# Attention 0: row groups of the array and paired banks for the score maxima, 128-row matmuls for the probabilities

### Which function is being tuned?

```python
# H, L = 16, 64; DH = 8, DHE = 4; t = 2048
q_lat = (x @ Wq_down).reshape(b, t, H, L)      # k_lat, v_lat alike
q_c = einsum('bthl,ld->bhtd', q_lat, Wq_up_c)  # q_e, k_c, k_e alike
v = einsum('bthl,ld->bhtd', v_lat, Wv_up)
q = concatenate([q_c, _apply_rope(q_e, cos, sin)], axis=-1)
k = concatenate([k_c, _apply_rope(k_e, cos, sin)], axis=-1)
scores = einsum('bhqd,bhkd->bhqk', q, k) * (1 / sqrt(DH))
scores = where(causal[None, None], scores, -inf)
att = softmax(scores, axis=-1)
y = einsum('bhqk,bhkd->bhqd', att, v)
return y.transpose(0, 2, 1, 3).reshape(b, t, c) @ Wc
```

### What does the change do?

The MX matmuls no longer read masked copies. The matmul of head i contracts 24 rows, partitions 32i to 32i + 23, of the unmasked query tile and of the key tile. Two heads make one step: their matmuls go to two neighbouring banks, the causal masks (still 128-row matmuls) follow, and one VectorE reduction over both banks, out of shape 128x2, takes both maxima. The four banks are handed out in pairs for MX, one by one for the others, and a step waits for the last user of each of its banks. The TQ masks of GpSimd are gone; the query tile has two buffers. The order within a tile of queries is now chunk, then pair of heads, where it was head, then chunk. The prob side keeps its masks and its 128-row matmuls.

```diff
-                    add(start - 6, "MASK", "TQ", g, 0)
-                    add(start - 5, "MASK", "TQ", g, 1)
                     for t in range(GT):
                         width = g * GT + t + 1
-                        for hd in range(4):
-                            for c in range(g + 1):
-                                k0, k1 = width * c // (g + 1) * P, width * (c + 1) // (g + 1) * P
-                                add(m_at(done), "MX", g, t, hd, c, k0, k1, item)
+                        for c in range(g + 1):
+                            k0, k1 = width * c // (g + 1) * P, width * (c + 1) // (g + 1) * P
+                            for pair in range(2):
+                                add(m_at(done), "MX", g, t, pair, c, k0, k1, item)
                                 item += 1
-                                done += (k1 - k0) / P / 4
+                                done += (k1 - k0) / P / 2
...
+                if step[0] > quad * BLOCKS + ALIGN:
+                    cursor, quad = 0, quad + 1
+                if step[2] == "MX":
+                    cursor += cursor % 2
+                    bank = cursor % 4
+                    pair = [last[bank], last[bank + 1]]
+                    same = None not in pair and of(pair[0]) == of(pair[1])
+                    placed.append((step, bank, [max(pair, key=steps.index)] if same else pair))
+                    last[bank] = last[bank + 1] = step
+                    cursor += 2
...
             elif kind == "MX":
-                g, t, hd, c, k0, k1, item = args
-                if t == hd == c == 0:
-                    pe.wait_ge(qm_done, 8 * quad + 2 * g + 2)
-                    pe.wait_ge(tqk_done, 8 * quad + 2 * g + 2)
-                o = ps[:, bank, 0:k1 - k0]
+                g, t, pair, c, k0, k1, item = args
+                pe.sem_inc(pe_turn, 1)
+                w = k1 - k0
                 diag = k1 == (g * GT + t + 1) * P
-                last = nc.tensor.matmul(o, qT_m[:, g % 2, hd, t * P:(t + 1) * P], kT_m[:, k0:k1], start=True, stop=not diag)
+                for i in range(2):
+                    rows = slice(32 * (2 * pair + i), 32 * (2 * pair + i) + QUAD_K)
+                    last = nc.tensor.matmul(ps[:, bank + i, 0:w], qn_a[g % 2][rows, t * P:(t + 1) * P], kT_m[rows, k0:k1], start=True, stop=not diag)
                 if diag:
-                    last = nc.tensor.matmul(o[:, k1 - k0 - P:], cmaskT[:], identb[:], start=False, stop=True)
+                    for i in range(2):
+                        last = nc.tensor.matmul(ps[:, bank + i, w - P:w], cmaskT[:], identb[:], start=False, stop=True)
                 last.then_inc(mx_ps, 1)
...
             if kind == "MX":
-                g, t, hd, c, k0, k1, item = args
+                g, t, pair, c, k0, k1, item = args
                 dve.wait_ge(mx_ps, MXS * quad + item + 1)
-                nc.vector.tensor_reduce(out=mx0[:, g % 2, t, hd, c:c + 1], in_=ps[:, bank, 0:k1 - k0], axis=AX.X, op=ALU.max).then_inc(mx_done, 1)
+                nc.vector.tensor_reduce(out=mx0[:, g % 2, t, 2 * pair:2 * pair + 2, c:c + 1], in_=ps[:, bank:bank + 2, 0:k1 - k0], axis=AX.X, op=ALU.max).then_inc(mx_done, 1)
```

More of the change, by code:

```diff
@@ L100, in program @@
         with ExitStack() as s:
-            qn_a = sb("qn_a", [P, GW], F32R, s)
+            qn_a0 = sb("qn_a0", [P, GW], F32R, s)
         sb("region_cwpad", [P, GW])
@@ L160, in program @@
             kstack = sb("kstack", [P, TILES, 4, HR], F32R, s)
-            qT_m = sb("qT_m", [P, 2, 4, GW], F32R, s)
+            yeT = sb("yeT", [P, 2, 4, GW], F32R, s)
             vq = sb("vq", [P, TILES, 3 * 9 + 32], F32, s)
@@ L199, in program @@
         qT_b = [[xT_lo[:, hd * GW:(hd + 1) * GW] for hd in range(4)], [qT_b1[:, 0, :], qT_b1[:, 1, :], qT_b2[:, 0, :], qT_b2[:, 1, :]]]
+        qn_a = (qn_a0[:], yeT[:, 0, GROUPS - 1, :])
         with ExitStack() as s:
@@ L270, in program @@
         y1t_ps = sem("y1t_ps")
+        pe_turn = sem("pe_turn")
         mask_step = sem("mask_step")
-        qm_done = sem("qm_done")
         bm_done = sem("bm_done")
@@ L1030, in program @@
         LAG = 76
+        ALIGN, CUT = LAG - 0.5, LAG + 7
         def a0_steps():
@@ L1045, in a0_steps @@
                     tb = end + 4
-                    build = max(tb - 2 * BLOCKS, base - 56 + 4 * g) if g < 3 else base + 12
+                    build = max(tb - 2 * BLOCKS, base - 52 + 4 * g) if g < 3 else base + 12
                     add(build, "RAW", g)
                     add(build + 1, "BUILD", g)
-                    add(start - 10, "TQ", g)
-                    add(start - 7 if g else base, "TK", g)
+                    add(start - 7 if g else base - 1, "TQ", g)
+                    add(start - 7 + 0.01 if g else base - 0.99, "TK", g)
                     done = before[g]
-                    add(start - 6, "MASK", "TQ", g, 0)
-                    add(start - 5, "MASK", "TQ", g, 1)
                     for t in range(GT):
                         width = g * GT + t + 1
-                        for hd in range(4):
-                            for c in range(g + 1):
-                                k0, k1 = width * c // (g + 1) * P, width * (c + 1) // (g + 1) * P
-                                add(m_at(done), "MX", g, t, hd, c, k0, k1, item)
+                        for c in range(g + 1):
+                            k0, k1 = width * c // (g + 1) * P, width * (c + 1) // (g + 1) * P
+                            for pair in range(2):
+                                add(m_at(done), "MX", g, t, pair, c, k0, k1, item)
                                 item += 1
-                                done += (k1 - k0) / P / 4
+                                done += (k1 - k0) / P / 2
                     add(end - 0.01, "MC", g)
@@ L1090, in a0_steps @@
             steps = sorted(steps, key=lambda s: s[0])
-            placed, users = [], []
+            placed, last, cursor, quad = [], [None] * 4, 0, 0
+            of = lambda step: "T" if step[2] in ("TQ", "TK") else step[2]
             for step in steps:
-                if step[2] in ("TQ", "TK", "MX", "TB", "TO", "YT", "WC", "P1", "P2", "P3", "P4"):
-                    placed.append((step, len(users) % 4, users[-4] if len(users) > 3 else None))
-                    users.append(step)
+                if step[0] > quad * BLOCKS + ALIGN:
[8 more added lines that the diff above has]
+                    cursor += 2
+                elif step[2] in ("TQ", "TK", "TB", "TO", "YT", "WC", "P1", "P2", "P3", "P4"):
+                    bank = cursor % 4
+                    placed.append((step, bank, [last[bank]]))
+                    last[bank] = step
+                    cursor += 1
                 else:
-                    placed.append((step, None, None))
+                    placed.append((step, None, []))
             return placed
@@ L1108, in a0_walk, with a0_wait_user @@
                 if first <= at < last:
-                    act_on(eng, quad_of(quad), kind, args, bank, before_it and (quad_of(before_it[1]), *before_it[2:]))
+                    act_on(eng, quad_of(quad), kind, args, bank, [(quad_of(b[1]), *b[2:]) for b in before_it if b])
         def a0_window(eng, act_on, start):
-            a0_walk(eng, act_on, start, LAG)
+            a0_walk(eng, act_on, start, CUT)
             with eng.Fori(0, QUADS - 1) as q:
-                a0_walk(eng, act_on, BLOCKS + LAG, 2 * BLOCKS + LAG, lambda quad: q + (quad - 1))
-            a0_walk(eng, act_on, 3 * BLOCKS + LAG, 5 * BLOCKS)
+                a0_walk(eng, act_on, BLOCKS + CUT, 2 * BLOCKS + CUT, lambda quad: q + (quad - 1))
+            a0_walk(eng, act_on, 3 * BLOCKS + CUT, 5 * BLOCKS)
         MX_CREDIT = 1000
-        MXS, SS = 160, 160
+        MXS, SS = 80, 160
         def a0_wait_bank(pe, before_it):
-            if before_it is None:
-                return
-            quad, kind, g, *rest = before_it
+            for quad, kind, g, *rest in before_it:
+                a0_wait_user(pe, quad, kind, g, rest)
+        def a0_wait_user(pe, quad, kind, g, rest):
             if kind == "MX":
@@ L1161, in a0_pe_step @@
         def a0_pe_step(pe, quad, kind, args, bank, before_it):
+            if kind == "MX" and args[1] == args[2] == args[3] == 0:
+                wait_apart(pe, tqk_done, 8 * quad + 2 * args[0] + 2, pe_turn)
             a0_wait_bank(pe, before_it)
@@ L1225, in a0_pe_step @@
                     w = slice(t * P, (t + 1) * P)
-                    last = split3(pe, ps[:, bank, w], qT_m[:, 0, g, w], qT_m[:, 1, g, w], wc_hi[:], wc_lo[:])
+                    last = split3(pe, ps[:, bank, w], yeT[:, 0, g, w], yeT[:, 1, g, w], wc_hi[:], wc_lo[:])
                 last.then_inc(wc_ps, 1)
@@ L1266, in a0_act_step @@
                 else:
-                    if not first or g:
-                        act.wait_ge(qm_done, 8 * quad + 2 * g)
-                    nc.scalar.activation(qn_a[:], ps[:, bank, :], ACT.Copy).then_inc(tqk_done, 1)
```

(22 more changed lines are left out.)

### Where does the old version spend its time?

How to read it: one execution, slowest core, us unless ns; L and a number is a source line. 1 busy time by engine, 2 the same in 40 slices (tenths; PEclk the granted TensorE clock), 3 DMA queues, 4 the chain that set the end, 5 groups by cost and what they waited for, 6 DMA issues and landing times.

```text
span 1617.0 us, 25550 instructions
## 1 busy us (share of the span) xinstructions
PE 1465.1 (91%) x7612; PEld 1032.7 (64%) x7612; DVE 1140.1 (71%) x2429; ACT 965.1 (60%) x1647; POOL 374.1 (23%) x470
## 2 busy tenths in 40 slices
PE   4999996999999999999989999878988799878887
PEld 3787774555555555555557787666766588766666
DVE  6567776976766767677327778778787677867765
ACT  3678862166666666666768888644543355444454
POOL 7000003223132130310000002844443000034444
PEclk9999997999999999999989999989998799999999
DMA  6111100000000000000003111122221100022222
GB/s 190 37 40 53 40 27 1 1 1 2 1 3 1 1 3 1 1 1 1 1 28 125 47 52 40 66 79 78 104 80 59 39 13 19 28 79 80 104 79 79
DMA packets 23949, 68.08 MB, mean 42 GB/s; under 512 B 2592, under 2 KB 13088, under 8 KB 19552
## 3 DMA queue, kind: packets, MB, share of 16 engines
q1 hardware_dynamic: 23120, 66.67, 11.9%
q10 hardware_dynamic: 720, 0.04, 0.0%
HBM read 65.26 MB, written 1.44 MB: 41 GB/s over the span
## 4 chain that ended last, share of the span: by engine, by line
PE 68%; DVE 18%; ACT 6%; issue 6%; POOL 1%; DVEq 0%; DMA 0%; ACTq 0%; POOLq 0%
PE ps L457 12%; PE ps L458 11%; PE ps L459 11%; PE ps L1199 9%; PE ps L1177 9%; PE ps L1157 9%; DVE hs L936 3%; DVE mx L1307 2%; ACT hs_hi L880 2%; DVE xn L433 1%; PE ps L1574 1%; DVE hs_lo L912 1%; PE ps L1201 1%; PE ps L1179 1%; DVE nt L419 1%
## 5 line engine op out<-in xcount | busy, mean ns | idle before, releaser
L1307 DVE TENSOR_REDUCE mx<-ps 128x1 f32<-128x512 f32 (+3 forms) x640 | 352.5, 605 | 136.2 <-PE ps L1177 84.5
L1287 ACT ACTIVATE prob<-ps 128x512 f32<-128x512 f32 (+3 forms) x640 | 304.1, 535 | 152.4 <-PE ps L1199 75.4
L1177 PE MATMUL ps<-kT_m,qT_m 128*128 128x512 f32 (+3 forms) x640 | 231.2, 429 | 4.5 <-POOL qT_m L1365 1.9
L724 ACT ACTIVATE h<-ps,b1T 128x512 f32<-128x512 f32 x256 | 165.7, 682 | 74.6 <-PE ps L459 65.0
L735 DVE TENSOR_TENSOR h_lo<-h,h_hi 128x1024 fp32r<-128x1024 f32 x128 | 158.8, 1242 | 46.1 <-ACT h_hi L729 45.9
L1177 PEld LDWEIGHTS ps<-kT_m,qT_m 128*128 128x128 f32 x640 | 117.7, 197 | 111.6 <-DVE mx L1307 89.0
L912 DVE TENSOR_TENSOR hs_lo<-hs,hs_hi 128x512 fp32r<-128x512 f32 x136 | 121.3, 892 | 86.5 <-ACT hs_hi L880 85.5
L834 POOL TENSOR_TENSOR sgw<-sg,cwb1a 128x512 f32<-128x512 f32 x64 | 87.6, 1372 | 302.0 <-ACT sg L898 300.1
L1157 PE MATMUL ps<-prob,vq 128*32 128x512 f32 (+3 forms) x1280 | 149.9, 541 | 0.0
L880 ACT ACTIVATE hs_hi<-hs 128x512 fp32r<-128x512 f32 x136 | 85.7, 630 | 102.9 <-DVE hs L936 95.3
L729 ACT ACTIVATE h_hi<-h 128x1024 fp32r<-128x1024 f32 x128 | 135.8, 1061 | 6.3
(11 more groups left out here) (231 smaller groups left out, 2933.2 us busy)
## 6 DMA issues: line engine op xcount, KB each, us to landing
cwb<-cwd SPq DMA_DIRECT2D x32, 512.0 KB, 3.5
cwb1a<-cwd SPq DMA_DIRECT2D x16, 1024.0 KB, 4.7
cwb1b<-cwd SPq DMA_DIRECT2D x16, 1024.0 KB, 4.7
wraw<-in_W SPq DMA_DIRECT2D x16, 256.0 KB, 3.3
m1raw<-in_m SPq DMA_DIRECT2D x1, 3264.0 KB, 11.8
tabq<-in_rope SPq DMA_DIRECT2D x8, 256.0 KB, 3.1
tabk<-in_rope SPq DMA_DIRECT2D x4, 512.0 KB, 4.3
a0raw<-in_a0down SPq DMA_DIRECT2D x1, 1536.0 KB, 11.1
```

The costliest lines, as they stand in the source:

```text
L724: nc.scalar.activation(h[:, c, :], ps[:, c, :], ACT.Gelu, bias=b1T[:, e * CH + c:e * CH + c + 1]).then_inc(h_done, 1)
L1177: last = nc.tensor.matmul(o, qT_m[:, g % 2, hd, t * P:(t + 1) * P], kT_m[:, k0:k1], start=True, stop=not diag)
L1287: nc.scalar.activation(prob[:, (u % 2) * 4 + hd, jd * P:], ps[:, 4 + i % 3, jd * P:], ACT.Exp, scale=SCALE0).then_inc(exp0_done, 1)
L1307: nc.vector.tensor_reduce(out=mx0[:, g % 2, t, hd, c:c + 1], in_=ps[:, bank, 0:k1 - k0], axis=AX.X, op=ALU.max).then_inc(mx_done, 1)
```

### How long did it take before?

| what | value |
|---|---|
| median of three runs | 1619.9 us (1618.02 to 1623.43) |
| profiled execution | 1618.77 us, span 1617.0 us |
| TensorE busy | 1465.1 us, 91% of the span |
| VectorE busy | 1140.1 us, 71% |
| ScalarE busy | 965.1 us, 60% |
| GpSimd busy | 374.1 us, 23% |
| granted TensorE clock, mean | 0.959 of full |

### Faster or slower?

Run time went up by 2.9%.

The changed kernel takes 1668.95 us (median of four runs, 1666.84 to 1671.81) against 1621.66 us for the kernel before in the same rounds: a ratio of 1.0287, with a 95% interval of 1.0246 to 1.0328. It is 47 us slower. The profiled execution has a span of 1668.8 us.

A forecast was written before the change was run, and what follows sets the result against it. The prediction took TensorE to set the pace where the change acts. From 1619.9 us it took 48 for row groups and 4 for wide reductions, and added 7 for coarser hand-over: about 1575 us, range 1535 to 1620.

The forecast's parts named there:

- the row groups' term: Max side's matmuls of line 1177: two row groups working at once save a third of about 145 us, 48 us.
- the pairs' two terms: Max side: wide reductions save 4 us in the first quad; coarser hand-over costs 5 to 10 us, entered as 7.
- a 13% shorter stretch: From 650 to 750 us, VectorE at about 72% and ScalarE at 64% leave room for a stretch 13% shorter.
- A pair on two row groups would cost TensorE 0.30 us instead of 0.45, saving 48 us: Line 1177: loads of 0.15 us apiece set a pair's cost at about 0.30 us, near 0.45 before; saves 48 us.
- The clock might fall because little of the array works: Rival: granted clock falls from 1.00 while pairs' coarser waits remain, about 1635 us; slower by over 0.3% had chance 0.12.
- the rival: Strongest other side: row groups do not overlap, or the clock falls; about 1635 us, slower by over 0.3% at 0.12.
- no overlap at all: Rival's other form: row groups do not overlap one another, coarser waits remain; about 1635 us, slower at chance 0.12.
- The pairs' coarser hand-over costs 5 to 10 us: Max side: pairs wait for two-bank reductions near 1.2 us, and row-group/full-array changes may drain TensorE; 5 to 10 us lost.
- The first stretch, bound by VectorE, gains 4 us from half as many reductions: First quad's lone max side, 250 to 320 us, VectorE busy 55.39 of 70 us: twice as wide reductions may save 4 us.
- GpSimd's masks give nothing by themselves: Masks taken from GpSimd are off the chain of waits, TensorE's alone from 640 to 700 us, so removing them gains nothing.

### Why was the prediction wrong?

**What the time went on.** The main cause of the 47 us is the pairing of banks, which I had priced at 5 to 10 us. With pairs, wide reductions and full-array masked matmuls the kernel took 1660.3 us, 38 us above the kernel before. Some 5.6 of these are a later start of the max side (279.83 instead of 274.20 us) in that test, where the masks are back, and not the pairs'. The row groups on top brought it to 1668.95, another 9 us, where I had counted on 48 us less. I forecast 45 us less and got 47 more: of these 92 us the row groups' term makes 57, and the pairs' two terms (4 us saved by wide reductions, 7 lost by coarser hand-over) make 35. That VectorE and ScalarE must leave room for a 13% shorter stretch was a slip as well: a third of the 31.0% that line 1177 holds in the chain is 10%. Nothing hung on it.

**A pair on two row groups would cost TensorE 0.30 us instead of 0.45, saving 48 us.** This step failed. The two matmuls do overlap, but the weight loads around them are no longer hidden, and the neighbours pay what the pair saves. Timeline at full clock (1193, 1195 and 1177 are the max side's line, 1216, 1218 and 1199 the prob side's), the kernel before, the changed kernel, then the kernel with pairs on the full array:

```profile
500.82 0.73 PE L1177 MATMUL ps<-kT_m,qT_m 128*128 128x512 f32 x2
...
501.39 0.63 PE L1199 MATMUL ps<-xT_lo,xT_hi 128*128 128x512 f32 x2
...
501.86 0.39 PE L1177 MATMUL ps<-kT_m,qT_m 128*128 128x512 f32 x1
```

```profile
506.28 0.50 PE L1193 MATMUL ps<-kT_m,yeT 24*128 24x512 f32 x2
506.71 0.30 PEld L1216 LDWEIGHTS ps<-qT_b,xT_hi 128*128 128x128 f32 x2 [0.24 <-issue]
506.71 0.74 PE L1216 MATMUL ps<-qT_b,xT_hi 128*128 128x512 f32 x2
...
507.37 0.18 PEld L1193 LDWEIGHTS ps<-kT_m,yeT 24*128 24x128 f32 x2 [0.37 <-issue]
507.37 0.44 PE L1193 MATMUL ps<-kT_m,yeT 24*128 24x384 f32 x2
```

```profile
431.07 0.73 PE L1195 MATMUL ps<-kT_m,qT_m 128*128 128x512 f32 x2
431.41 0.42 PEld L1218 LDWEIGHTS ps<-qT_b,xT_hi 128*128 128x128 f32 x2
431.64 0.62 PE L1218 MATMUL ps<-qT_b,xT_hi 128*128 128x512 f32 x2
```

A pair's two 24-row matmuls ended 0.50 us after they began, where a single one takes 0.49 us (the kernel before with its max side narrowed, at full clock) and two full ones 0.73. But on the full array the next load begins at 431.41, while the matmuls run, and the next matmul starts 0.57 us after the pair did; with row groups the next load waits until 506.71, 0.43 us after the pair's start, and after the prob side's two matmuls the pair's load waits again (0.37 us idle), so that these take 0.66 us where the kernel before had 0.47 (501.39 to 501.86 us). So the pair saved 0.14 us, near the forecast 0.15, and the two prob-side matmuls behind it gave back 0.19: two of each took 1.09 us (506.28 to 507.37) and 1.04 us before (500.82 to 501.86). The pair's own loads, by which I had sized its 0.30 us, were not the limit: two took 0.18 us. The Trainium skill, "TensorEngine Tiling (Array Packing)", Key Properties, says that changing the tiling mode drains TensorE; the trace agrees, with those 0.24 and 0.37 us of idle weight loading on either side of the pair. With two 24-row matmuls added behind each pair on the other two row groups, the loads between narrow matmuls began while those ran, and only the full-array load behind them came after 0.65 us of idle time. Wherever the clock was full, the row groups did save something against the pairs on the full array. ScalarE writes the output tile oT once per group of queries, 16 times in all. From its second to its fourth write, with the clock full, the changed kernel took 92.46 us and the pairs on the full array 95.20: about 2.7 us in each of three quads and near 9 us in all. Most of it goes with the hand-over of whole pairs: where both kernels hand over bank by bank, it is 92.05 against 92.50 us.

**The clock might fall because little of the array works.** I had this only as the rival, beside no overlap at all, and at no cost in the sum; it is true in part and ate the 9 us. In the changed kernel the clock stood at 0.50, the 1.2 GHz level, from 290 to 345 us (0.94 before), and fell at two turns between quads. Not all of that fall is the row groups': with the same pairs on the full array the clock from 290 to 345 us was 0.72, with TensorE busy 46.38 of the 55 us (52.99 before). Those two turns, fourth to sixth and eighth to tenth write of oT, took 51.36 and 53.90 us, against 45.33 and 46.57 with the same pairs on the full array: 6.0 and 7.3 us. At the third turn the clock was full in both, and they took 42.65 and 42.85 us. With 2.8 us more from first to second write, these stretches of low clock took about 16 us more, against 9 won elsewhere. The first stretch took 6.6 us more as well (78.85 against 72.26), which the start 6.4 us earlier without masks made up for. Two added 128-row matmuls behind each of the first 44 pairs brought the clock to 1.00 in the first stretch and won 5.9 us of it back, and 2.9 up to the second write; as many 24-row ones left it at 0.50. That the two turns lost their time to the clock is argued from where it was low, not shown by a run.

**The pairs' coarser hand-over costs 5 to 10 us.** The mechanism was right and far under-sized: it measured 14 to 19 us. A pair holds two of four banks until one reduction over both, 1064 ns on average, has ended, and VectorE may not start until both are full. Reducing and handing over bank by bank won back 19 us with masked copies (1660.3 to 1641.1) and 14 us with row groups (1668.95 to 1655.0); the width of the reduction and the hand-over were changed together, so their shares are not known.

**What is left of the pairs.** 19 us above the kernel before remain when pairs on the full array are handed over by bank. Some 5 us of them are a later start (first max-side matmul at 279.09 us instead of 274.20), which belongs to that test and not to the change. For the rest, near 15 us, the even dealing of banks is the likeliest cause, not shown by itself, as that kernel keeps the order by pairs of heads too: a lone transpose uses up a pair's place, and 30 of the 320 pairs wait for the reduction of the pair just before them, a count taken from the list of steps. Setting the query transpose apart makes them 45 and took 5.3 us more (1665.6), or 0.35 us each; by that the 30 are worth an estimated 10 us, from a difference whose intervals overlap.

**The first stretch, bound by VectorE, gains 4 us from half as many reductions.** Wrong in sign. The row that it was read from, 250 to 320 us, had TensorE busy for 57.58 us, longer than VectorE's 55.39; only from 290 to 320 us was VectorE the fuller, 29.97 of 30 us against 28.02. From the first max-side matmul to the first oT write it went from 59.85 to 78.85 us. VectorE had less to do, but it was no longer kept fed: it was busy 49.43 of the 55 us from 290 to 345 before, and 40.83 after. In this stretch the pairs (72.26 us on the full array, at a clock of 0.72 from 290 to 345 us) and the still lower clock add up.

**GpSimd's masks give nothing by themselves.** This held in the main: without them the first max-side matmul came at 273.40 instead of 274.20 us. Only in the paired order, where they end later, did they cost more (279.83 us).

### What carries over to other kernels?

When four buffers are shared between a filling and an emptying engine, making the unit two buffers leaves only two; count, in the real order of steps, how many units then wait for the one just before, and price that before the saved instructions. Between full-array matmuls, narrow row-group matmuls gain little, as the loads at each border are exposed; whether they would pay where many stand together on different groups was not tried here. And see whether the stretch keeps its clock: here it stood at 0.50 where narrow matmuls made up over half of TensorE's busy time (28.0 of 47.7 us).

### What did the runs show of the hardware?

In these runs the granted clock did not go by TensorE's busy time alone. With the kernel before and its max side's matmuls narrowed to 24 rows, TensorE was busy for all 55.00 us from 290 to 345 us at a clock of 0.50. With pairs on the full array handed over by bank, it was busy less and had 0.91; with pairs handed over whole, less again, and 0.72. First the one, then the other:

```profile
290.00:345.00 55.00, 50.39 (x220) 28.26 (x220) 48.06 (x94) 15.75 (x38) 16.73 (x29) 0.91 0.00 1
```

```profile
290.00:345.00 55.00, 46.38 (x169) 25.47 (x169) 44.77 (x50) 9.96 (x23) 13.16 (x20) 0.72 0.00 0
```

Of the two kernels on the full array, the one that was busy less had the lower clock. The closest comparison of narrow with full matmuls is that of the added matmuls behind the first 44 pairs: from 290 to 320 us the clock was 1.00 with 128-row ones (busy 29.76 of 30 us) and 0.50 with 24-row ones (27.60).

The Trainium skill, "TensorE: Matmul & The Clock Gate", What's actually happening, has the clock set by how busy TensorE has been recently. Here busy time alone does not account for it, and the measurement decides. Narrowing the max side's matmuls to 24 rows, with nothing else changed, made the kernel before 14% slower (1845.8 us, mean clock 0.77 over the attention), where the two changes together cost 2.9%: the pairs are slow by themselves, yet they are what keeps the row groups from costing far more. At full clock a full-array load began 0.43 us after two 24-row matmuls on two row groups, and 0.42 us after a single one, where it began 0.23 us after a single 128-row one. How much of the 14% is clock and how much are exposed loads was not separated by a run. An estimate: in a stretch with the clock at 1.00 in both kernels the narrowed one took 28.29 against 23.58 us, 20% more; that would be some 110 us of the 558 from first matmul to last oT write, about half of the 237 us by which the last write came later.
